# K projected in four pieces of 256 columns, and V pieces 1 to 3 ahead of the output projection

### What does this kernel compute?

```python
q = layernorm(x) @ Wq.T + bq
k = ctx @ Wk.T + bk
v = ctx @ Wv.T + bv
x = x + (softmax(q @ k.T / sqrt(8)) @ v) @ Wo.T + bo     # in 16 heads
xn = layernorm(x)
e = argmax(mean(xn, tokens) @ Wr + br)                    # one expert for each example
x = x + relu(xn @ W1[e] + b1[e]) @ W2[e] + b2[e]
```

### Which lines change?

K is projected in four pieces of 256 columns, in steps -2, 0, 1 and 2. Piece 1 goes to the second half of `bank_g`, the others to the second half of `bank_e`. V piece 0 waits for K piece 0 alone; V pieces 1 to 3 are issued right behind the scores of the same step and ahead of the output projection. V pieces 2 and 3 wait for all four `low_k`. The pieces of the K stack that the DMA queue writes become four as well.

```diff
-        KGROUPS = [(0, PIECE), (PIECE, 2 * PIECE), (2 * PIECE, B)]
+        KGROUPS = [(g * PIECE, (g + 1) * PIECE) for g in range(B // PIECE)]
 
         def k_bank(g):
-            return flat(bank_e) if g == 2 else bank_e[:, 1, :]
+            return bank_g[:, 1, :] if g == 1 else bank_e[:, 1, :]
...
-                if t == 1:
-                    stack_k(1)
-                if t == 2:
-                    stack_k(2)
+                if t in (1, 2, 3):
+                    stack_k(t)
...
-                if t in (0, 1):
+                if t in (0, 1, 2):
                     high_k(t + 1)
...
             def project_k(g):
-                pe.wait_ge(ctx_in[g], 16)
-                if g >= 1:
-                    pe.wait_ge(klo_done, g)
-                if g == 2:
-                    pe.wait_ge(v_act, 2)
+                pe.wait_ge(ctx_in[min(g, 2)], 16)
+                if g == 1:
+                    pe.wait_ge(bo_done, 1)
+                if g >= 2:
+                    pe.wait_ge(v_act, 2 * (g - 1))
...
             def project_v(c):
                 if c == 0:
                     pe.wait_ge(cst_in[1], 16)
+                    pe.wait_ge(klo_done, 1)
+                else:
+                    pe.wait_ge(klo_done, min(c + 2, 4))
                 pe.wait_ge(ctx_in[min(c, 2)], 16)
-                pe.wait_ge(klo_done, min(c + 2, 3))
...
-                if t in (0, 1):
+                if t in (0, 1, 2):
                     project_k(t + 1)
                 if live(t + 1):
                     project_q(t + 1)
                 if t == -1:
                     project_bv()
+                if t == 0:
+                    project_v(t)
                 if live(t - 1):
                     scores_t(t - 1, 0)
                     scores_t(t - 1, 1)
+                if t in (1, 2, 3):
+                    project_v(t)
                 if live(t - 5):
                     up(t - 5, 0)
                 if live(t - 2):
                     project_o(t - 2)
-                if 0 <= t <= 3:
-                    project_v(t)
...
-                if t in (0, 1):
+                if t in (0, 1, 2):
                     low_k(t + 1)
```

More of the change, by code:

```diff
@@ L147, in xattn_moe_kernel @@
         ctx_in = [sem(f"ctx_in{k}") for k in range(len(CLOADS) - 1)]
-        kstack_in = [sem(f"kstack_in{k}") for k in range(3)]
+        kstack_in = [sem(f"kstack_in{k}") for k in range(B // PIECE)]
         qstack_in = [sem(f"qstack_in{k}") for k in range(QB)]
@@ L378, in diag_k @@
                 some = slice(PIECE * c, PIECE * (c + 1))
-                pool.wait_ge(kstack_in[min(c, 2)], 16 * 3)
+                pool.wait_ge(kstack_in[c], 16 * 3)
                 nc.gpsimd.tensor_scalar(k_diag[:, :, some, h, :],
@@ L458, in place_k @@
             def place_k(c, slots):
-                act.wait_ge(khi_done, min(c, 2) + 1)
+                act.wait_ge(khi_done, c + 1)
                 for m in slots:
@@ L650, in scores_t @@
                     if n == 0:
-                        pe.wait_ge(bo_done, 1)
+                        pe.wait_ge(klo_done, 2)
                     if n >= 3:
@@ L692, in up @@
                     pe.wait_ge(xn2t_done, min(n + 2, B))
+                    if n == 0:
+                        pe.wait_ge(klo_done, B // PIECE)
                 elif live(n + 6):
```

### Where does the old version spend its time?

The page is one execution under the profiler, slowest core; times in us unless marked ns, Lnnn a source line. Parts: engine busy times, 40 slices in busy tenths (PEclk is TensorE's granted clock), DMA queues, the critical chain, the costliest instruction groups (busy, mean ns, idle before and its releaser), DMA issues.

```text
span 155.5 us, 4000 instructions
## 1 busy us (share of the span) xinstructions
PE 140.2 (90%) x1188; PEld 104.5 (67%) x1188; DVE 112.9 (73%) x366; ACT 101.2 (65%) x262; POOL 107.4 (69%) x190
## 2 busy tenths in 40 slices
PE   7873968979778999999999999999999999987993
PEld 5541544555545868687878787878787876876882
DVE  6479857999969979797979798878778864641211
ACT  2323489997787686979777777777666649235440
POOL 8225996978989997799968777777381965655110
PEclk9999699999999999999999999999999999999999
DMA  4985643621347072817182818181717245155331
GB/s 129 308 258 156 228 163 117 237 97 50 102 155 235 27 216 80 256 40 255 43 211 80 265 35 273 28 281 17 267 28 245 75 155 187 15 176 184 100 121 38
DMA packets 20229, 23.07 MB, mean 148 GB/s; under 512 B 3952, under 2 KB 15600, under 8 KB 20208
## 3 DMA queue, kind: packets, MB, share of 16 engines
q1 hardware_dynamic: 18352, 21.93, 44.5%
q10 hardware_dynamic: 1856, 0.88, 2.0%
HBM read 12.58 MB, written 2.10 MB: 94 GB/s over the span
## 4 chain that ended last, share of the span: by engine, by line
PE 67%; DVE 11%; POOL 8%; DMA 5%; issue 4%; ACT 3%; SPq 1%; ACTq 0%; POOLq 0%; DVEq 0%
PE bank_q L737 18%; PE bank_e L698 9%; PE bank_g L628 8%; PE bank_f L698 7%; DVE negmax L825 4%; PE bank_a L617 3%; PE bank_f L677 3%; PE bank_a L671 3%; PE bank_e L724 3%; PE bank_a L660 3%; DMA ctx_sb<-in_ctx_t 3%; DMA ew<-in_experts 2%; POOL xn L374 2%; PE bank_e L581 2%; PE bank_f L712 2%
## 5 line engine op out<-in xcount | busy, mean ns | idle before, releaser
L737 PE MATMUL bank_q<-ew,hid_t 128*128 128x128 f32 x256 | 34.7, 280 | 0.5 <-ACT hid_t L526 0.5
L737 PEld LDWEIGHTS bank_q<-ew,hid_t 128*128 128x128 f32 x256 | 30.9, 192 | 1.2 <-issue 1.2
L374 POOL TENSOR_SCALAR xn<-x,mv,rstd 128x128 f32<-128x128 f32 x32 | 25.3, 799 | 1.7
L414 POOL TENSOR_TENSOR x_b<-x,ew 128x256 f32<-128x256 f32 x16 | 11.7, 728 | 21.4 <-DMA ew<-in_experts 21.2
L526 ACT ACTIVATE hid_t<-bank_e,ew 128x256 f32<-128x256 f32 x32 | 13.7, 495 | 9.8 <-PE bank_e L698 9.8
L698 PE MATMUL bank_e<-xn_t,ew 128*128 128x256 f32 x64 | 17.7, 399 | 0.0
L628 PE MATMUL bank_g<-probs_t,v_all 128*32 128x256 f32 x256 | 17.1, 385 | 0.0
L698 PE MATMUL bank_f<-xn_t,ew 128*128 128x256 f32 x64 | 16.6, 381 | 0.1
L405 POOL TENSOR_TENSOR heads_n<-heads_t,inv_sum 128x256 f32<-128x256 f32 x16 | 10.1, 632 | 7.8 <-DVE inv_sum L897 7.8
L846 DVE TENSOR_TENSOR x<-bank_a,x_bo 128x256 f32<-128x256 f32 x16 | 6.7, 421 | 10.5 <-PE bank_a L671 10.5
L526 ACT ACTIVATE hid_t<-bank_f,ew 128x256 f32<-128x256 f32 x32 | 13.3, 465 | 1.6 <-PE bank_f L698 1.6
(11 more groups left out here) (86 smaller groups left out, 380.7 us busy)
## 6 DMA issues: line engine op xcount, KB each, us to landing
q_stack<-q_parts SPq DMA_DIRECT2D x48, 128.0 KB, 2.6
ew<-in_experts SPq DMA_DIRECT2D x16, 320.0 KB, 3.3
ew<-in_experts SPq DMA_DIRECT2D x16, 258.0 KB, 2.7
out_y<-y_sb SPq DMA_DIRECT2D x16, 128.0 KB, 3.2
x_sb<-in_x SPq DMA_DIRECT2D x2, 768.0 KB, 6.8
k_stack<-k_parts SPq DMA_DIRECT2D x6, 128.0 KB, 2.7
k_stack<-k_parts SPq DMA_DIRECT2D x3, 256.0 KB, 2.9
cst<-in_consts ACTq DMA_DIRECT2D x1, 260.0 KB, 4.1
```

The source lines that it names most:

```text
L374: nc.gpsimd.tensor_scalar(xn2[:, par, q, :], x1[:, n % NX, q, :], mv2[:, par, q, 0:1], rstd2[:, par, q, :], ALU.subtract, ALU.mult).then_i ...
L414: nc.gpsimd.tensor_tensor(x1_b2[:, n % 2], x1[:, n % NX], b2_of(n).unsqueeze(1).to_broadcast([P, QT, D]), ALU.add).then_inc(x1b2_done, 1)
L737: mm = nc.tensor.matmul(bank_q[:, 0, q * P:(q + 1) * P], hid_t[:, n % 2, c, q * P:(q + 1) * P], w2_of(n, c), start=(c == 0 and q == 0), st ...
```

### How fast was the old version?

| what | before |
|---|---|
| median of three executions | 156.95 us |
| the profiled execution, its span | 157.29 us, 155.5 us |
| PE busy (TensorE matmul) | 140.2 us, 90% |
| DVE (VectorE) | 112.9 us, 73% |
| POOL (GpSimd) | 107.4 us, 69% |
| ACT (ScalarE) | 101.2 us, 65% |
| chain that ended last | PE 67%, DVE 11%, POOL 8%, DMA 5%, issue 4%, ACT 3% |

### Faster or slower?

The kernel now needs 1.9% more time.

The changed kernel took 159.75 us (median of four executions, 159.12 to 161.29), the kernel before 157.26 us on the same chip: a ratio of 1.0189, with a 95% interval of 1.0143 to 1.0236. It is slower, and above the predicted range of 155.7 to 158.1 us.

A forecast was written before the change was run, and what follows sets the result against it. In steps 0 to 3 no engine was taken as full: a chain from engine to engine bounds them, mostly TensorE from about 47 us. The terms -1.6 + 1.4 + 0.35 gave about +0.15 us, 157.1 us; range 155.7 to 158.1.

The forecast's parts named there:

- Step 0: V piece 0 runs in the 2.71 us in which TensorE stood still; removes little by itself.
- Step 1: K piece 2 starts earlier and takes about 0.7 us instead of 2.04, so its eviction starts earlier; gain about 1.6 us.
- Step 2: V piece 2, ahead of the output projection, waits for the fourth low part of K; VectorE stands still, loss about 1.4 us.
- Step 3: Nothing new is waited for; V piece 3 holds the output projection back by 0.65 us, loss about 0.35 us.
- the three terms: The forecast's gain in step 1 and losses in steps 2 and 3: -1.6, +1.4 and +0.35 us.
- The strongest way to slower: TensorE's step 2 wait lowers its clock, or step 1 gains only about 0.6 us; near 158.2 us, chance of slower 0.22.

### Why was the prediction wrong?

**The outcome and its cause.** The change made the kernel slower, 159.75 us against 157.26 (ratio 1.0189), where 157.1 us and no change were forecast, with 158.1 as the upper bound. V piece 2, now ahead of the output projection, waits for the low part of K piece 3, which VectorE takes only behind its maxima. TensorE stood still for 1.10 us there and 0.50 us more behind the projection. Then its clock fell to the lower level, 1.2 GHz, from 29.5 to 36.2 us. With only that low part taken earlier, the kernel took 157.06 us and had no such stretch, though K still came in four pieces and V still stood in front. So the wait is the root. It costs in two ways: about 1.2 us directly (157.41 us with the wait and 156.20 us without it, both with TensorE kept at full clock by products of zeros), and the rest through the clock. With the wait left in place and the gaps filled with products of zeros, the kernel took 157.41 us instead of 159.75.

**Step 0, V piece 0 fills TensorE's idle time and brings little by itself: right.** V piece 0 ran at 11.96 us without a wait, and the time from the first maximum to that of the next example changed only from 4.56 to 4.47 us.

**Step 1, the narrower K piece 2 gains about 1.6 us: mis-sized.** The gain was 0.71 us (from the maxima of example 0 to those of example 2, 10.33 us instead of 11.04). The forecast gave K piece 2 the 0.70 us of a Q projection at full clock; it took 1.19, since TensorE was at half clock from 15.8 to 22.6 us. With products of zeros in step 0 and full clock, the stretch takes 9.44 us, the gain of 1.6 that was forecast. But most of that isn't the change's: the kernel before, with products of zeros in the same gap, takes 10.09 us. Of the 1.6 us, 0.95 come from the clock and 0.65 from the change. The forecast compared two rows at different clocks: the wide K piece 2 took its 2.04 us at half clock, and with TensorE kept at full clock it takes 1.10. So 1.6 us come out only where the clock rises along with the change.

**Step 2, VectorE waits for the output projection and loses 1.4 us: right in mechanism, somewhat small.** From the maxima of example 2 to the residual sum of example 0 it took 6.44 us instead of 4.69, a loss of 1.75, with VectorE idle for 1.03. At full clock, with the wait in place, the loss is 1.59.

**Step 3, nothing new is waited for and V piece 3 costs 0.35 us: the step that failed.** From the first to the second residual sum it took 8.30 us instead of 5.85, a loss of 2.45. At full clock, with the wait of step 2 left in place, the same stage takes 6.18 us: a loss of 0.33, as forecast. The other 2.12 us are the half clock. The forecast saw the new idle time in step 2 and priced it once, on VectorE; its sum left out what it does to TensorE in the step behind it, and named that only as a rival. Of the 3.3 us by which the trace exceeds the forecast, step 3 makes 2.1, step 1 0.9 and step 2 0.35. At equal clock the three terms are -0.65, +1.59 and +0.33: the change costs 1.27 us there, so the forecast would have been too low even without the second stretch, mostly by the term of step 1. Ahead of the fall TensorE was busy for 1.90 of the 3.50 us from 26.0 to 29.5; with the low part taken early 3.00, in the kernel before 3.20, and in neither did the clock fall there.

The Trainium skill, in "TensorE: Matmul & The Clock Gate", Part 1, says that a monitor of how busy the engine has been gates its clock between 1.2 and 2.4 GHz. The traces agree: the granted clock is 0.50 or 1.00 in the long stretches, and with products of zeros in both gaps, which serve no result, its mean was 1.00 in eight of ten executions.

**The strongest way to slower, the new wait lowering the clock or step 1 gaining only about 0.6 us, 158.2 us: the right rival, priced too low.** Each was set at about 1 us, and both came. The lower clock cost 2.12 us in step 3. Step 1 gained 0.71, but as the kernel ran not for the reason given, that the transfer of the maxima holds the scores: K piece 2 and Q came late at half clock. At full clock, with the gaps filled, the scores did wait 0.61 us for that transfer. The three terms as measured give -0.71 + 1.75 + 2.45 = 3.5 us from the first maximum on, beside 2.5 us in the medians and 2.3 us in the spans. The profiled execution of the changed kernel reached its first maximum 1.05 us sooner than the other, which makes up the difference to the spans.

**What stays open.** With V put back behind the output projection the trace lost the wait and the second stretch, but the time was 158.21 us (156.96 to 159.13), more than forecast. Its traced execution reached the first maximum 1.08 us later than the changed kernel's, and took 0.68 us more than the kernel before from the maxima of example 2 to the residual sum of example 0; its slower executions had lower mean clocks and weren't traced. So only traced executions show that the second stretch goes with the wait. With only the gap of step 2 filled, step 3 was cured (6.18 us), but the time stayed at 159.21 us, as its first stretch at half clock ran from 11.6 to 25.2 us. How long the first stretch lasts differs between executions, and what sets that stays open.

### What carries over to other kernels?

Work that is moved ahead of the product that the next engine waits for brings its own waits along: list them, and see where on the other engine's list the releasing instruction stands. Here one place on VectorE's list was worth 2.7 us (159.75 us against 157.06). Where a change makes TensorE stand still, price the idle time where it is and then read the granted clock of the step behind it; part of a gain or a loss can be the clock alone, so compare at equal clock, with the gaps filled. The same holds for the rows of a forecast: a duration read at half clock and one read at full clock don't give a difference.

### What did the runs show of the hardware?

- The second stretch at half clock came behind two short gaps, 1.10 and 0.50 us, with products between and around them. In the two traced executions in which products of zeros filled the first gap it did not come. Once there, it lasted 6.7 us, of which TensorE was busy for 6.24.
- The fall at the start of the kernel isn't tied to an instruction. The changed kernel and the one with only the gap of step 2 filled are the same up to step 2, and the clock fell at 15.8 us in one and at 11.6 us in the other.
- By the durations, the recorded clock missed a low stretch at the start. In the kernel before it reads 1.00 from 5 to 10 us, yet K piece 0 took 1.19 us, as much as K piece 2 took in the changed kernel at a granted 0.50, and the first Q projection 0.98; in the changed kernel they took 0.81 and 0.70. Of the eight profiled executions, five have the slow K piece 0 and reach the first maximum at 12.6 to 12.8 us, and three the faster one and reach it at 11.8. The Trainium skill, in "TensorE: Matmul & The Clock Gate" under "Seeing it yourself", says that clock-gate events in a trace have been seen to be unreliable and should be cross-checked; the durations here bear that out.
